# Two units of feed-forward weights move from the weight products to the fifth and sixth token block

## The edit

`FOLD_UNITS` gives one unit in place of two after groups 5 and 6, so that 12 units and not 14 are formed beside the weight products. `BLOCK_UNITS` gives blocks 4 and 5 four units in place of three. The 36 units, their sums and where they are stored stay the same. Two more units use the single buffer of the token blocks, whose unsummed blocks are copied from DRAM to DRAM by GpSimd's queue and not stored from the buffer.

```diff
-        FOLD_UNITS = (1, 2, 2, 2, 2, 2, 2, 1)
-        BLOCK_UNITS = (3, 3, 3, 3, 3, 3, 4, 0)
+        FOLD_UNITS = (1, 2, 2, 2, 2, 1, 1, 1)
+        BLOCK_UNITS = (3, 3, 3, 3, 4, 4, 4, 0)
```

## What the kernel has to compute

```python
# x: 16 sequences of 2048 tokens, 1024 wide, f32
x = x + attn(layernorm(x))     # one head, decay mask, softmax over all keys
x = x + ffn(layernorm(x))
def ffn(x):                    # w_gate, w_up (3072, 1024), w_down (1024, 3072): int32
    gate = x @ (w_gate / 127).T
    up = x @ (w_up / 127).T
    return (silu(gate) * up) @ (w_down / 127).T
```

## Baseline

| what | before |
|---|---|
| time, median of 3 runs | 3997.75 us (3986.21 to 4007.37) |
| the profiled execution: time; span of its slowest core | 3993.13 us; 3991.6 us |
| spans of the 8 cores | 3966.7 to 3991.6 us |
| TensorE busy over the span | 3879.6 us (97%) |
| VectorE, GpSimd, ScalarE busy | 60%, 41%, 29% |
| 217 to 232 us (opening of block 0): TensorE busy; granted clock | 2.10 of 15 us; 0.66 |
| 640 to 727 us (a block's length, three units): TensorE; VectorE busy | 86.71; 69.06 of 87 us |
| 727 to 814 us (the next such length): TensorE; VectorE busy | 86.69; 69.31 of 87 us |
| 814 to 922 us (from there to the scores): TensorE busy | 93.36 of 108 us |

### One profiled run, no edit

The page is one execution under the profiler, slowest core; times in us unless marked ns, Lnnn a source line. Parts: engine busy times, 40 slices in busy tenths (PEclk is TensorE's granted clock), DMA queues, the critical chain, the costliest instruction groups (busy, mean ns, idle before and its releaser), DMA issues.

```text
span 3991.6 us, 72946 instructions; the slowest of 8 cores (3966.7 to 3991.6 us)
## 1 busy us (share of the span) xinstructions
PE 3879.6 (97%) x26172; PEld 2563.1 (64%) x26172; DVE 2380.8 (60%) x3054; ACT 1142.1 (29%) x1652; POOL 1624.0 (41%) x1350
## 2 busy tenths in 40 slices
PE   8979999998999999999999999999999999999999
PEld 3434444446757657567564877868586867768585
DVE  4477787753646447456475765657465655656463
ACT  3224334431212112112031332324232323324241
POOL 0046665550426236155173442515152433525152
PEclk9989999998999999999999999999999999999999
DMA  6787777787778787786778755556464655556563
GB/s 171 164 202 201 202 196 210 195 149 230 214 236 238 244 256 215 252 265 220 247 212 257 219 167 182 173 175 188 158 204 153 204 162 184 176 175 184 163 189 116
DMA packets 419943, 792.88 MB, mean 199 GB/s; under 512 B 47875, under 2 KB 148739, under 8 KB 419588
## 3 DMA queue, kind: packets, MB, share of 16 engines
q1 hardware_dynamic: 402308, 742.58, 61.2%
q0 software_dynamic: 11520, 24.65, 4.7%
q10 hardware_dynamic: 5760, 20.97, 1.4%
HBM read 663.76 MB, written 154.68 MB: 205 GB/s over the span
## 4 chain that ended last, share of the span: by engine, by line
PE 75%; DMA 7%; POOL 6%; issue 5%; ACT 3%; DVE 2%; SPq 2%; DVEq 0%; POOLq 0%; ACTq 0%
PE ps L2156 29%; PE ps L2181 15%; PE ps L2039 11%; PE ps L1972 6%; PE ps L2093 6%; PE ps L2110 4%; DMA vb_lo<-vl_scr 3%; PE ps L1873 2%; POOL psm L858 2%; POOL p_lo L878 1%; POOL psm L860 1%; DMA fbuf<-wffn 1%; DMA cq_scr<-cq 1%; PE ps L1903 1%; PE ps L2009 1%
## 5 line engine op out<-in xcount | busy, mean ns | idle before, releaser
L2156 PE MATMUL ps<-xf_hi,wgu 128*128 128x256 bf16 x5376 | 1174.2, 273 | 0.0
L2156 PE MATMUL ps<-xf_lo,wgu 128*128 128x256 f16 x5376 | 1174.2, 273 | 0.0
L1779 DVE TENSOR_TENSOR cb<-cb,ps 128x512 f32<-128x512 f32 x768 | 493.2, 682 | 301.4 <-PE ps L2156 301.0
L2156 PEld LDWEIGHTS ps<-xf_lo,wgu 128*128 128x128 bf16 x5376 | 526.0, 98 | 61.9
L2156 PEld LDWEIGHTS ps<-xf_hi,wgu 128*128 128x128 bf16 x5376 | 526.1, 98 | 61.5
L931 POOL TENSOR_TENSOR hsum<-h 128x256 f32<-128x256 f32 x288 | 201.2, 726 | 885.4 <-DVE h L1789 885.4
L1972 PE MATMUL ps<-qs_hi,kb_hi 128*128 128x256 bf16 x1792 | 492.4, 275 | 25.4 <-DMA kb_lo<-kl_scr 12.2
L2181 PE MATMUL ps<-wdb,hf_hi 128*128 128x512 bf16 x1344 | 509.4, 379 | 0.0
L2181 PE MATMUL ps<-wdb,hf_lo 128*128 128x512 bf16 x1344 | 509.4, 379 | 0.0
L1972 PE MATMUL ps<-qs_lo,kb_hi 128*128 128x256 f16 x1792 | 492.4, 275 | 0.0
L1972 PE MATMUL ps<-qs_hi,kb_lo 128*128 128x256 bf16 x1792 | 492.3, 275 | 0.0
(11 more groups left out here) (201 smaller groups left out, 5788.9 us busy)
## 6 DMA issues: line engine op xcount, KB each, us to landing
wgu<-wgu_scr SPq DMA_DIRECT2D x672, 256.0 KB, 2.7
wdb<-wd_scr SPq DMA_DIRECT2D x168, 512.0 KB, 3.9
kb_hi<-kh_scr SPq DMA_DIRECT2D x224, 256.0 KB, 4.0
kb_lo<-kl_scr SPq DMA_DIRECT2D x224, 256.0 KB, 5.3
vb_hi<-vh_scr SPq DMA_DIRECT2D x219, 256.0 KB, 5.2
vb_lo<-vl_scr SPq DMA_DIRECT2D x219, 256.0 KB, 6.7
xsA<-x SPq DMA_DIRECT2D x32, 512.0 KB, 8.0
x_scr<-ob SPq DMA_DIRECT2D x32, 512.0 KB, 5.3
```

The costliest lines, as they stand in the source:

```text
L1779: e.tensor_tensor(cb[:, cs], cb[:, cs], BANKS[bank % NBANK], op).then_inc(gu_v, 1)
L2156: ins = e.matmul(BANKS[b % NBANK][:, m * TH:(m + 1) * TH], wgu[slot][:, m * 512 + c * 128:m * 512 + (c + 1) * 128], x[:, x0:x0 + TH], star ...
```

## Timing with the edit

Faster: a run takes 0.53% less time than it did.

The changed kernel took 3981.13 us (median), and the ratio of its runs to those of the kernel before is 0.9947, with a 95% interval from 0.9924 to 0.9970: about 21 us off, between 12 and 30. Over the remaining executions that have the time of every core on record (16 of the kernel before, 8 of the changed one), the slowest core took 3994.7 and 3977.2 us in the mean, and the mean of the 8 cores 3978.4 and 3963.9 us. So the mean core gained 14.5 us and the slowest 17.5.

A forecast was written before the change was run, and what follows sets the result against it. TensorE was taken to bound the kernel where the units go to, not where they come from. 14 us gained at block 0 less 2 us lost in blocks made 12 us off 3997.75: 3986 us, from 3975 to 3998.

The forecast's parts named there:

- The main cause of the gain: Opening of block 0: two units fewer ready the low half before TensorE runs out at 219 us; the 13.0 us wait goes.
- GpSimd's list: Block 0: GpSimd's sums, begun at 226.50 us behind the last load, move up some 14 us; the rest of the block follows.
- the lateness: Opening of block 0: low half comes at 230.75 us, behind units waiting for their loads and for stores of earlier sums.
- The blocks' price: Two more fourth units, in blocks 4 and 5, lose 1 us for each block, 2 us in all.
- the wait foreseen: Blocks 5 and 6: a values' low half and the normalisation, about 2.7 us, must precede the transpose; some 2 us slack.
- The slower rival: Fourth unit's load lands late, normalisation misses the transpose by 10 us in both blocks, clock falls: about 4006 us; chance 0.05 for slower by over 0.5%.
- TensorE carries this gain: From block 0 on: the 14 us gained there are carried by TensorE through to the kernel's end.

## Review

### Why the prediction was right, and what it left out

**The main cause of the gain is the one forecast.** At the opening of block 0 TensorE stood still for 13.0 us (11.3 and 9.9 in the means of the 8 cores, two profiles) until VectorE had taken the low half of the last weight product, which stood behind two units of weights in VectorE's list. With two units fewer that piece came at 216.54 us in place of 230.75, the wait was gone, and the granted clock from 217 to 232 us was 1.00 instead of 0.66. The forecast said 215 us and 14 us gained; the first transpose that TensorE makes in block 1 moved from 339.4 to 325.5 us (means of the 8 cores, two profiles each), 13.9 us. When VectorE alone was held up by 13 us in the changed kernel, that transpose came at 338.8 us and the first score product at 921.2, no earlier than in the kernel before (918.3 and 920.1): without an early VectorE there is no lead. (That hold-up delayed all that follows on VectorE, so this piece isn't tried apart from the normalisation behind it.) With 12 units in the fold and no fourth units added, two units of w_down left out, the mean core ended at 3964.0 us, against 3978.4 before and 3963.9 with the whole change.

**GpSimd's list was rightly counted as part of it, but as a companion.** The forecast had the sums on GpSimd, which began at 226.50 us behind the last load, "also move up". They did, to 211.56. The runs showed that this is a condition and not an addition: with 14 units and only VectorE's order changed, the low half was early (215.24 us) and its wait gone, yet the first transpose of block 1 moved by 4.7 us only, because GpSimd still waited to issue the last load until 222.74 us, and the normalisation's scale and ScalarE's first eviction wait behind it. It takes fewer turns of load, sums and store, since both lists wait for the same ones. One unit fewer in place of two cut the wait to 3.8 us but moved the transpose by 5.7 us. The forecast put the lateness down to loads and stores alone. But one sum that VectorE formed ahead of the low half took 4.06 us beside GpSimd's sums, where the median one took 0.42: by these two numbers some 3.6 of the 13.0 us, an estimate, go with the two engines working side by side.

**The blocks' price was forecast at 2 us in all, and it is about that.** Blocks 4 and 5 took 1.5 and 2.6 us longer in two profiles of the change, and 2.9 us with the two fourth units alone and 14 units still in the fold. Most of it is the wait foreseen: the normalisation, behind the unit's sums and three low halves of the values, is late for the transpose, by 0.2 to 2.0 us in block 5 and by 0 to 1.2 in block 6, core by core. VectorE had room on average (69 of 87 us) and lacked it only at that place. The slower rival, in which the transpose misses by 10 us and the clock falls, didn't come about.

**The sum was low.** 12 us were forecast, 3986 us in 3975 to 3998; the ratio says 21 us, with 12 as its nearest bound, and the time was 3981.13. Ahead of the scores the account closes: 14 us less 2 were forecast, and the first score product came 11.4 us earlier. The step that was mis-sized is that TensorE carries this gain, and no more, through to the end. Behind the first score 1264 to 1290 us pass until the feed-forward part, by core and execution, where TensorE waits for the loads of keys and values; neighbouring cores that begin the scores within 5.1 us of each other take 1279.6 us in the mean, others 1269.8. The Trainium skill, page "HBM Reference", section "Specifications (TRN2)", says that two cores share the bandwidth of one domain of memory; by that, cores in step would ask for their loads at the same time, and the pairs agree with it. That bandwidth is what these loads lack isn't shown. The mean core gained 14.5 us and the slowest 17.5, so 3 to 6 us of the gain lie behind the first score. In the profiles they are those of the close pairs: the stretch took 1270.3 us with the change and 1275.3 before, but for the pairs that weren't close 1270.1 and 1270.6, and 1 of 8 pairs was close with the change, 3 of 8 before. Whether the change brings this (by setting neighbours apart) or it was luck stays open; the two fourth units alone didn't shorten that stretch (1276.7 us).

### What to carry to other kernels

Background work in an engine's in-order list can cost more than its busy time, by what stands behind it while it waits for its own loads and stores; look up which piece of foreground work follows it, on every engine that it touches. Two lists held by the same chain of buffers have to be freed together: moving the piece ahead on one of them was worth 4.7 us, taking two units out of the chain 13.9. And a stage in which an engine has 20% of its time free can still pay for more work, here 1.5 to 2.9 us for two units, if that falls ahead of the one piece that the bottleneck waits for next.

### What the runs showed of the hardware

- The wait cost more than its length: the first eight products after 13.0 us of standing still took 3.49 us, against 1.89 for eight like them later on; from 226 to 232 us, when TensorE did nothing, the granted clock was 0.50, the lower of TensorE's two levels (1.2 and 2.4 GHz), and from 232 to 236 us, the stretch with those products, 0.58. Without the wait it was 1.00 from 217 to 232 us.
- A unit's sum on VectorE (128x512, bf16) took longer only beside arithmetic of GpSimd. In the fold of the kernel before, on core 1, none of the 59 sums with no such neighbour took over 0.43 us; the 11 others took 0.40 to 4.06 us. In the changed kernel five sums, some of them beside GpSimd's, took 4.37 us together, against 1.77 for five alone.
- Neighbouring cores within 5.1 us of each other at the start of the scores took 9.8 us longer over the next 1270 than others, 40 pairs in ten profiles. Within one execution the cores took times that lie 8 to 22.5 us apart over that stretch, about what this change is worth.
- A fourth unit costs more in an early block: two of them cost 4.2 us in blocks 1 and 2, 1.5 to 2.9 in blocks 4 and 5. The first transposes of the blocks behind them were up to 3.5 us late there and up to 2.4 us here; why wasn't tried.
